# Sign units stored from ScalarE's queue, quantized rows stored a block earlier, layer norm 2 statistics taken along with the adds, and the last rows written in two halves

## The chip, the cores and the metric

The kernel runs on all 8 cores of one Trainium2 chip, one batch element per core, without communication between cores. The time is that of the slowest core, in microseconds (us) on the device. Engines: PE is TensorE, ACT is ScalarE, DVE is VectorE, POOL is GpSimd; SP only issues DMAs. ACT and POOL issue DMAs too, each into a queue of its own.

## The reference, cut to what matters

```
x: [8, 2048, 2048] f32, one [2048, 2048] per core
q, k, v, b = x@Wq, x@Wk, x@Wv, sigmoid(x@Wb)       # 16 heads of 128
attn  = linear attention, causal, in chunks: o = tril(q k^T) u + S q,  u = b*v
h     = layernorm(x + attn @ Wo)
xq    = quantize(rms_norm(h))                       # integers times a row scale
g, u  = silu(xq @ sign(W_g).T), xq @ sign(W_u).T    # W_g, W_u: [8192, 2048]
y     = layernorm(h + (g*u) @ sign(W_d).T)          # W_d: [2048, 8192]
```

## The kernel before, in words

**Stage A, projections (16 blocks m).** A block m is one head group (4 heads) by one quarter of the rows. PE makes 16 groups of 16 matmuls per block: for w = 0 to 3 (q, k, beta, v) and j = 0 to 3 a group into PSUM bank `pr[j]`. ACT empties the groups of w = 0, 1, 2 (L492, L494, L496), DVE those of w = 3. A group (w, j) may only start when the group (w-1, j), four groups earlier, has been emptied (L606). Between the groups stand small matmuls of the attention scan of the block before.

**The sign strips, beside it.** The three FFN weights come in as 192 strips of 1 MB f32. ACT loads strip i+2 on its own queue (L455) after it has taken the sign of strip i to fp8 (L472). Two strips make a unit n, in one of two buffers `s8[n % 2]`. Units come in twelves (one expert, 1/8 of the hidden size): the first eight hold gate and up weights, for which POOL makes four sums in the buffer (L258 to L263; the products of the FFN use seven operand tiles instead of eight), the last four hold down weights and need none. Then the unit is stored to DRAM (`w8g`, 896 KB, L266; `w8d`, 512 KB, L253) by a DMA that POOL issues, on the queue on which POOL also loads all weights of the attention (`wa`, L244, four DMAs each) and x (L237). ACT's sign of unit n waits until the unit n-2 has left the buffer (L462). 76 strips are due in stage A, at a pace that `strips_due` sets by the groups emptied: one about every second group while w is 0, 1 or 2. The other 116 are taken during the FFN.

**Stage B, output projection, layer norm 1, quantization (16 row blocks b of 128).** PE multiplies by Wo (L684), DVE adds x (L838) and takes the statistics, ACT normalizes (L513) and rounds (L527, L533), PE transposes the rounded rows of block b-2 (L699), DVE copies them out of PSUM (L877, `evac_xq`). Rows of blocks 8 to 15 go to DRAM from four buffers `xqs`, so that block 10 waits for the store of block 8, 11 for 9, 14 for 12, 15 for 13 (L876). SP's program per block is: store h of block b (L319), load x of block b+2 (L315), and, from b = 11, store the rows of block b-3 (L325). At b = 9 SP shares the row scales through DRAM and waits for them (`share_is`), at b = 10 it loads the first two FFN weight tiles (L353).

**Stage C, FFN.** Two passes (1024 rows each) over 8 experts; q counts the expert in a pass, qq runs from 0 to 15 over both. Per expert PE runs 8 quads (i = 0 to 7, seven products of 8 matmuls each, L752) and then the down projection, 8 row blocks tb by 4 column groups dg (L778). SP loads the tile of quad n three quads ahead into a ring of 3 (`load_gu`); `load_wd`, the four down tiles, stood at i = 2 of each expert. DVE adds each down group into `acc` (L1004). In the last expert of a pass the sums of a row block are complete; layer norm 2 follows: DVE bn_stats over four quarters (L820), bn_aggr (L822), ACT a square root (L539), DVE two small operations (L826, L828), ACT the scaling (L545), SP the store (L370). For pass 0 this lies in the quads of qq = 8, for pass 1 in the last down projection.

Of the kernel before, what the change touches and what calls it, by code (L numbers as in the profile page):

```python
# [41 lines left out]
def build():  # L42
# [23 lines left out]
    with stack:  # L66
# [163 lines left out]
        def gpsimd_program(e):  # L230
# [16 lines left out]
            def unit(n):  # L247

                s = s8[n % 2]
                ei, r = n // 12, n % 12  # L250
                e.wait_ge(a_sg, 2 * n + 2)
                if r >= 8:
                    e.dma_start(w8d[ei * 4 + r - 8], s[:, 0:4096].bitcast(BF16),  # L253
                                ).then_inc(s_so[n % 2], 16)
                    return
                a11, a21, a12, a22, s1, s2, s4 = (s[:, i * 1024:(i + 1) * 1024] for i in range(7))
# [20 lines left out]
            for m in range(1, NM):  # L277
                for w in range(4):
                    while units < strips_due(m, min(w * 4 + 3, 11)) // 2:
                        unit(units)  # L280
                        units += 1
# [9 lines left out]
            for n in range(units, NUNIT):  # L291
                unit(n)


        def sync_program(e):
# [102 lines left out]
            for b in range(NB):  # L398
# [16 lines left out]
            for b in (13, 14, 15):  # L415
                store_xq(b)
            for ps in range(2):
                for q in range(NE):
                    qq = ps * NE + q
                    for i in range(8):  # L420
# [3 lines left out]
                        if i == 2:  # L424
                            load_wd(qq)
                        if qq == 0:
                            load_acc(0, i)
                        if qq == NE and i >= 2:
                            store_y(0, i - 2)
                        if qq == NE and i >= 3:  # L430
                            load_acc(1, i - 3)
                    if qq == NE:
                        store_y(0, 6)
                        load_acc(1, 5)
# [11 lines left out]
            for tb in range(8):  # L446
                store_y(1, tb)
            for tb in range(8):
                e.wait_ge(s_y[tb], 32)


        def scalar_program(e):
# [3 lines left out]

            def sign_strip(i):
# [26 lines left out]
            for m in range(NM):  # L484
                par = m % 2
                for w in range(3):
                    for j in range(4):
# [7 lines left out]
                        else:  # L495
                            e.activation(u_sb[par][:, cs], bank[:, :], AF.Sigmoid).then_inc(a_b, 1)  # L496
                        if m:
# [594 lines left out]
```

## Time and profile before

| what | value |
|---|---|
| runs (3) | 3756.27, 3995.6, 4238.48 us; median 3995.6 |
| profiled execution, its own time | 3763.77 us |
| its span on the slowest core (core 5) | 3762.2 us |
| spans of the 8 cores | 3741.9 to 3762.2 us |
| granted TensorE clock, mean of each core | 0.988 to 0.991 |
| stage A (first steady matmul to the start of the output projection) | about 54 to 1060 us |
| stage B | about 1060 to 1299 us |
| stage C | 1299 us to the end; last matmul near 3751 us |

A profile has 1.6 us more outside its span than in it (3763.77 against 3762.2). In the views, a row of a timeline gives start, length, engine, line, operation, tiles and count, and in brackets how long the engine stood idle just before and for what. Lines are those of the kernel before.

### The profile page before, as it was taken

The page shows a single profiled execution, that of the slowest core. Times are in us where ns is not written, and L with a number is a line of the kernel's source. Part 1 is how long each engine was busy: PE and PEld are TensorE (multiplying, and loading weights), DVE is VectorE, ACT ScalarE, POOL GpSimd, SP SyncE. Part 2 cuts the span into 40 slices and gives each one's busy share as a digit, 9 for nine tenths or more (in the row PEclk, how much of TensorE's full clock was granted, in tenths as well). Part 3 has the DMA queues.
Part 4 walks back from the last instruction along what each step waited for, and adds up shares of the span by engine and source line. Part 5 has one row for each costly group of instructions (what it writes and reads, how often), then busy time and mean ns, then how long its engine had stood idle before and what let it go on. Part 6 is the DMA issues. An engine that isn't in the chain of part 4 may idle for free.

```text
span 3762.2 us, 48265 instructions; the slowest of 8 cores (3741.9 to 3762.2 us)
## 1 busy us (share of the span) xinstructions
PE 3645.0 (97%) x17888; PEld 1691.7 (45%) x17888; DVE 1595.5 (42%) x2408; ACT 849.7 (23%) x892; POOL 613.9 (16%) x454
## 2 busy tenths in 40 slices
PE   6979999999999899999999999999999999999998
PEld 2434444444444344444444444444444444444443
DVE  0111121211166654444544445457444454454546
ACT  0222322222234412223223323304001010010012
POOL 1331341250200004142332314100000000000000
PEclk9989999999999999999999999999999999999999
DMA  9789578487534556766666667535322021120222
GB/s 177 194 227 226 199 195 228 175 221 204 147 140 164 179 205 212 237 223 211 235 233 214 227 209 249 182 106 193 117 72 81 31 91 62 40 91 30 82 72 90
DMA packets 103107, 608.33 MB, mean 162 GB/s; under 512 B 13408, under 2 KB 13536, under 8 KB 67040
## 3 DMA queue, kind: packets, MB, share of 16 engines
q1 hardware_dynamic: 47296, 277.90, 21.5%
q10 hardware_dynamic: 27648, 201.34, 17.0%
q0 software_dynamic: 27936, 126.01, 13.7%
q8 instruction: 150, 2.46, 0.3%
q14 instruction: 77, 0.63, 0.1%
HBM read 525.66 MB, written 130.03 MB: 174 GB/s over the span
## 4 chain that ended last, share of the span: by engine, by line
PE 89%; DMA 7%; ACT 1%; DVE 1%; POOL 1%; issue 1%; DVEq 0%; SPq 0%; ACTq 0%; POOLq 0%
PE pr L752 20%; PE pb L752 20%; PE pb L778 12%; PE pr L778 12%; PE pr L616 10%; PE pr L611 10%; PE pr L684 4%; DMA w8g<-s 3%; DMA w<-wa 1%; DMA w8d<-s 1%; DMA sxq<-xqs 1%; DMA sh<-xin 1%; DMA sis<-iscol 0%; ACT s L472 0%; PE pb L658 0%
## 5 line engine op out<-in xcount | busy, mean ns | idle before, releaser
L616 PE MATMUL pr<-w,xt 128*128 128x512 bf16 x2048 | 461.9, 385 | 44.5 <-ACT u L496 44.5
L611 PE MATMUL pr<-xt,w 128*128 128x512 bf16 x2048 | 456.8, 381 | 37.0 <-DMA w<-wa 37.0
L752 PE MATMUL pr<-xq,gu 128*128 128x512 f16 x2048 | 476.5, 381 | 10.1 <-DVE pr L931 4.9
L752 PE MATMUL pb<-xq,gu 128*128 128x512 f16 x2048 | 475.0, 380 | 2.7 <-DVE xqs L877 2.4
L472 ACT ACTIVATE s<-stripf 128x2048 fp8e4<-128x2048 f32 x192 | 366.1, 1907 | 413.4 <-PE pr L778 138.4
L778 PE MATMUL pr<-wd,p 128*128 128x512 fp8e4 x2048 | 452.5, 379 | 0.0
L778 PE MATMUL pb<-wd,p 128*128 128x512 fp8e4 x2048 | 452.5, 379 | 0.0
L752 PE MATMUL pb<-sum_t,gu 128*128 128x512 f16 x1536 | 352.6, 379 | 0.3 <-DVE u L919 0.3
L752 PE MATMUL pr<-sum_t,gu 128*128 128x512 f16 x1536 | 352.7, 379 | 0.0
L616 PEld LDWEIGHTS pr<-w,xt 128*128 128x128 bf16 x2048 | 200.2, 99 | 280.0 <-issue 58.2
L611 PEld LDWEIGHTS pr<-xt,w 128*128 128x128 bf16 x2048 | 198.5, 98 | 268.6 <-issue 44.4
L752 PEld LDWEIGHTS pr<-xq,gu 128*128 128x128 fp8e4 x2048 | 200.8, 98 | 253.9 <-issue 14.5
L752 PEld LDWEIGHTS pb<-xq,gu 128*128 128x128 fp8e4 x2048 | 200.6, 98 | 246.0 <-issue 6.8
L778 PEld LDWEIGHTS pr<-wd,p 128*128 128x128 bf16 x2048 | 200.4, 98 | 241.6
L778 PEld LDWEIGHTS pb<-wd,p 128*128 128x128 bf16 x2048 | 200.4, 98 | 241.6
L258 POOL TENSOR_TENSOR s<-s 128x1024 fp8e4<-128x1024 fp8e4 x64 | 127.8, 1997 | 1085.5 <-ACT s L472 1085.5
L1004 DVE SCALAR_TENSOR_TENSOR acc<-pb,iscol,acc 128x512 f32<-128x512 f32 x256 | 191.0, 750 | 229.2 <-PE pb L778 229.2
L1004 DVE SCALAR_TENSOR_TENSOR acc<-pr,iscol,acc 128x512 f32<-128x512 f32 x256 | 191.3, 750 | 221.8 <-PE pr L778 221.7
L481 ACT ACTIVATE p<-pr 128x512 f32<-128x512 f32 x64 | 38.2, 597 | 1047.6 <-PE pr L752 1047.6
L569 ACT ACTIVATE p<-pr 128x512 bf16<-128x512 f32 x256 | 152.9, 597 | 530.4 <-DVE pr L899 530.4
L684 PE MATMUL pr<-w,ot 128*128 128x512 bf16 x1024 | 227.4, 382 | 10.4 <-DVE xin L838 10.2
L752 PEld LDWEIGHTS pr<-sum_t,gu 128*128 128x128 fp8e4 x1536 | 150.4, 98 | 181.5 <-issue 0.8
(80 smaller groups left out, 2562.7 us busy)
## 6 DMA issues: line engine op xcount, KB each, us to landing
stripf<-wf ACTq DMA_DIRECT2D x192, 1024.0 KB, 7.0
gu<-w8g SPq DMA_DIRECT2D x128, 896.0 KB, 4.7
w8g<-s POOLq DMA_DIRECT2D x64, 896.0 KB, 7.8
w<-wa POOLq DMA_DIRECT2D x80, 512.0 KB, 39.2
wd<-w8d SPq DMA_DIRECT2D x64, 512.0 KB, 8.1
xt<-sx SPq DMA_DIRECT2D x12, 2048.0 KB, 13.7
w8d<-s POOLq DMA_DIRECT2D x32, 512.0 KB, 8.3
xin<-x SPq DMA_DIRECT2D x16, 1024.0 KB, 6.0
```

The costliest lines, as they stand in the source:

```text
L258: e.tensor_tensor(s1, a21, a22, op=ALU.add, saturate=False).then_inc(g_s[0], 1)
L472: e.activation(out, src, AF.Sign, saturate=False).then_inc(a_sg, 1)
L481: e.activation(p1_sb[:, :], ffn_bank(n % 2, 0)[:, :], AF.Identity).then_inc(a_p1, 1)
L569: e.activation(p_sb[:, fc * 1024 + th * 512:fc * 1024 + (th + 1) * 512], ffn_bank(0, k)[:, :], AF.Silu).then_inc(a_silu, 1)
L611: mm = e.matmul(pr[j][:, :], wbuf[blk % 6][:, j * 2048 + dc * 128:j * 2048 + (dc + 1) * 128], xt[par][:, dc * 512:(dc + 1) * 512], start=( ...
L616: mm = e.matmul(pr[j][:, :], xt[par][:, dc * 512 + j * 128:dc * 512 + (j + 1) * 128], wbuf[blk % 6][:, dc * 512:(dc + 1) * 512], start=(dc ...
L684: mm = e.matmul(pr[dg][:, :], ot[t % 2][:, fc * 512 + (b % 4) * 128:fc * 512 + (b % 4 + 1) * 128], wbuf[wo_slot(dg)][:, fc * 512:(fc + 1) ...
L752: mm = e.matmul(ffn_bank(is_u, k)[:, :].rearrange("p (b s) -> p b s", b=4), w[:, a * 1024 + d * 128:a * 1024 + (d + 1) * 128], x[:, :].rea ...
L778: mm = e.matmul(down_bank(tb, dg)[:, :], p_sb[:, kc * 1024 + tb * 128:kc * 1024 + (tb + 1) * 128], wd_w[dg][:, kc * 512:(kc + 1) * 512], s ...
L1004: e.scalar_tensor_tensor(acc[tb][:, cs], down_bank(tb, dg)[:, :], iscol[:, ps * 8 + tb:ps * 8 + tb + 1], acc[tb][:, cs], op0=ALU.mult, op1 ...
```

## The change

1. The store of a unit is issued by ACT, on ACT's queue, in front of the sign of the next unit's first strip (`store_unit`); POOL keeps only the four sums. The second strip of a unit no longer waits for the buffer.
2. SP stores the quantized rows of block b-2 right behind the store of h of block b, so each goes out one block earlier and ahead of the load of x.
3. SP loads the down tiles at i = 5 instead of i = 2 of each expert; stores of y and reloads of `acc` in qq = 8 come one quad earlier.
4. Layer norm 2 of pass 0: three quarters of the statistics at the head of quad i, the fourth, the aggregate and the scale inside it, row block i in quad i. Pass 1: each quarter right behind its add.
5. The last row block is scaled and written in two halves.

```diff
--- before.py
+++ after.py
@@ gpsimd_program
-            def unit(n):
+            def sums(n):
+                ei, r = n // 12, n % 12
+                if r >= 8:
+                    return
                 e.wait_ge(a_sg, 2 * n + 2)
...
                 e.tensor_tensor(s4, a12, s2, op=ALU.subtract, saturate=False).then_inc(g_s[3], 1)
-                e.wait_ge(g_s[2], done)
-                e.wait_ge(g_s[3], done)
-                e.dma_start(w8g[ei * 8 + r], s[:, :].bitcast(BF16)).then_inc(s_so[n % 2], 16)
@@ sync_program
                 store_h(b)
+                if b >= 10:
+                    store_xq(b - 2)
                 if b + 2 < NB:
                     load_xin(b + 2)
                 if b == 9:
                     share_is(0)
-                if b >= 11:
-                    store_xq(b - 3)
...
-            for b in (13, 14, 15):
-                store_xq(b)
+            store_xq(14)
+            store_xq(15)
...
-                        if i == 2:
+                        if i == 5:
                             load_wd(qq)
...
-            for tb in range(8):
+            for tb in range(7):
                 store_y(1, tb)
+            for i in range(2):
+                e.wait_ge(a_y, 16 + i)
+                cs = slice(i * 1024, (i + 1) * 1024)
+                e.dma_start(y_h[S - 128:S, cs], acc[7][:, cs]).then_inc(s_y[7], 16)
@@ scalar_program
+            def store_unit(n):
+                ei, r = n // 12, n % 12
+                if r < 8:
+                    e.wait_ge(g_s[2], ei * 8 + r + 1)
+                    e.wait_ge(g_s[3], ei * 8 + r + 1)
+                    e.dma_start(w8g[ei * 8 + r], s8[n % 2][:, :].bitcast(BF16),
+                                ).then_inc(s_so[n % 2], 16)
...
             def sign_strip(i):
                 n, half = i // 2, i % 2
                 s = s8[n % 2]
+                if half == 0 and n and 2 * n != NSA:
+                    store_unit(n - 1)
                 e.wait_ge(s_si[half], 16 * (n + 1))
-                if n >= 2:
+                if n >= 2 and half == 0:
                     e.wait_ge(s_so[n % 2], 16 * (n // 2))
@@ vector_program
+            def ln2_part(n, i):
+                c = 40 * (n % 2)
+                e.bn_stats(stats[:, c + i * 6:c + (i + 1) * 6], acc[n % 8][:, i * 512:(i + 1) * 512])
...
                             acc[tb][:, cs], op0=ALU.mult, op1=ALU.add).then_inc(v_acc, 1)
+                        if qq == 2 * NE - 1:
+                            e.drain()
+                            ln2_part(8 + tb, dg)
...
                     if qq == 2 * NE - 1:
-                        ln2_stats(8 + tb)
+                        ln2_var(8 + tb)
                         ln2_scale(8 + tb)
```

What the change makes of the order on three engines follows. ACT in the third projection block, from the evacuations of q on (`q_51`, `k_53` and `u_55` are the three evacuated tiles, `stripf` a strip, `s_0` and `s_1` the two unit buffers); before:

```order
L492 ACTIVATE q_51<-pr 128x512 x2
L472 ACTIVATE s_1_64<-stripf_61 128x2x1024
L455 DMA stripf_61<-wf 128x2048
L494 ACTIVATE k_53<-pr 128x512 x2
L472 ACTIVATE s_1_64<-stripf_62 128x2x1024
```

and after:

```order
L504 ACTIVATE q_51<-pr 128x512 x2
L460 DMA w8g<-s_0_63 128x3584
L484 ACTIVATE s_1_64<-stripf_61 128x2x1024
L453 DMA stripf_61<-wf 128x2048
L506 ACTIVATE k_53<-pr 128x512 x2
L484 ACTIVATE s_1_64<-stripf_62 128x2x1024
```

The store of a unit now stands on ACT between the evacuations, ahead of the next unit's first sign and of the next strip's load in the same queue.

SP from block 9 on (`sis` and `isbc` are the shared scales, `sh` the stored h, `xin` the loaded x, `gu` FFN tiles, `sxq` the stored quantized rows); before:

```order
L332 DMA sis<-iscol 128x8x1
L337 DMA isbc<-sis 128x1024
L319 DMA sh<-xin_72 128x2048
L315 DMA xin_72<-x 128x2048
L353 DMA gu_104<-w8g 128x3584
L353 DMA gu_105<-w8g 128x3584
L319 DMA sh<-xin_73 128x2048
L315 DMA xin_73<-x 128x2048
L325 DMA sxq<-xqs_77 128x1024 x2
```

and after:

```order
L327 DMA sis<-iscol 128x8x1
L332 DMA isbc<-sis 128x1024
L314 DMA sh<-xin_72 128x2048
L320 DMA sxq<-xqs_77 128x1024 x2
L310 DMA xin_72<-x 128x2048
L348 DMA gu_104<-w8g 128x3584
L348 DMA gu_105<-w8g 128x3584
L314 DMA sh<-xin_73 128x2048
L320 DMA sxq<-xqs_78 128x1024 x2
L310 DMA xin_73<-x 128x2048
```

The rows of block 8 (`xqs_77`) go out ahead of the load of x for block 12 instead of behind that for block 13; the sharing of the scales has not moved.

DVE at the very end, the last row block (`acc_95`); before:

```order
L1004 SCALAR_TENSOR_TENSOR acc_95<-pb,iscol,acc_95 128x512 x4
L820 BN_STATS stats<-acc_95 128x6 x4
L822 BN_AGGR stats<-stats 128x2
L826 RECIPROCAL stats<-stats 128x1
L828 TENSOR_SCALAR stats<-stats 128x1
```

and after, from the last add on:

```order
L1036 SCALAR_TENSOR_TENSOR acc_95<-pb,iscol,acc_95 128x512
L931 BN_STATS stats<-acc_95 128x6
L936 BN_AGGR stats<-stats 128x2
L853 RECIPROCAL stats<-stats 128x1
L855 TENSOR_SCALAR stats<-stats 128x1
```

Three of the four statistics now stand between the adds, each behind a drain.

## Rows read from the trace of the kernel before

**Rows 1.** The waits, whole span: who waited for whom, us in total, times, longest.

```profile
ACT s L472 <- PE pr L778: 138.4, 26, 11.3
...
ACT s L472 <- DMA w8g<-s: 103.0, 7, 32.9
...
PE pr L616 <- ACT u L496: 44.5, 4, 22.1
...
PE pr L684 <- DVE xin L838: 10.2, 2, 8.2
...
PE pr L752 <- DVE pr L931: 4.9, 1, 4.9
```

**Rows 2.** The timeline of PE in stage A.

```profile
186.44 7.07 PE L616 MATMUL pr<-w,xt 128*128 128x512 bf16 x32
...
223.60 9.35 PE L616 MATMUL pr<-w,xt 128*128 128x512 bf16 x32 [22.06 <-ACT u L496]
...
857.18 9.99 PE L616 MATMUL pr<-w,xt 128*128 128x512 bf16 x32 [6.87 <-ACT u L496]
```

**Rows 3.** The timeline of POOL before the first of these stalls.

```profile
158.91 4.25 POOL L244 DMA_DIRECT2D w<-wa  x8
166.30 2.00 POOL L258 TENSOR_TENSOR s<-s 128x1024 fp8e4<-128x1024 fp8e4 x1 [3.14 <-ACT s L472]
...
174.94 0.59 POOL L266 DMA_DIRECT2D w8g<-s  x1 [0.57 <-POOL s L263]
```

**Rows 4.** The timeline of ACT at the first stall and ahead of the second.

```profile
171.60 1.90 ACT L472 ACTIVATE s<-stripf 128x2048 fp8e4<-128x2048 f32 x1
...
220.44 1.91 ACT L472 ACTIVATE s<-stripf 128x2048 fp8e4<-128x2048 f32 x1 [32.92 <-DMA w8g<-s]
...
325.47 1.91 ACT L472 ACTIVATE s<-stripf 128x2048 fp8e4<-128x2048 f32 x1 [2.25 <-DMA stripf<-wf]
...
333.00 1.91 ACT L472 ACTIVATE s<-stripf 128x2048 fp8e4<-128x2048 f32 x1 [2.43 <-DMA stripf<-wf]
```

**Rows 5.** The tile `stripf` from 166 to 174 us: two strip loads, issue to landing.

```profile
DMA to landing us min/median/max: 17.2/17.4/17.6
```

**Rows 6.** Windows, all of stage A: length, busy us of each engine, clock, DMA share, GB/s.

```profile
54.00:1060.00 1006.00, 961.47 (x5288) 469.85 (x5287) 183.05 (x310) 249.67 (x264) 265.94 (x214) 0.97 0.74 199
```

**Rows 7.** The timeline of DVE where stage B runs into stage C.

```profile
1259.48 1.29 DVE L877 CAST xqs<-pb 128x1024 f16<-128x1024 bf16 x2 [9.93 <-DMA sxq<-xqs]
...
1266.14 2.47 DVE L838 TENSOR_TENSOR xin<-xin,pr 128x512 f32<-128x512 f32 x4
...
1315.07 1.29 DVE L877 CAST xqs<-pb 128x1024 f16<-128x1024 bf16 x2 [4.46 <-DMA sxq<-xqs]
```

**Rows 8.** The timeline of PE there, and in the eighth expert.

```profile
1266.96 16.80 PE L684 MATMUL pr<-w,ot 128*128 128x512 bf16 x64 [8.22 <-DVE xin L838]
...
1317.29 3.46 PE L752 MATMUL pr<-xq,gu 128*128 128x512 f16 x8 [4.95 <-DVE pr L931]
...
1327.48 5.22 PE L752 MATMUL pb<-xq,gu 128*128 128x512 f16 x16 [2.38 <-DVE xqs L877]
...
2453.45 3.33 PE L752 MATMUL pr<-xq,gu 128*128 128x512 f16 x8 [3.60 <-DMA gu<-w8g]
```

**Rows 9.** The timeline of SP: the last `load_wd` of pass 0; the load of x for block 13.

```profile
1251.52 0.33 SPq L315 DMA_DIRECT2D xin<-x  x1
...
2414.18 33.51 SPq L365 DMA_DIRECT2D wd<-w8d  x4
```

**Rows 10.** The timeline of DVE over the last row blocks.

```profile
3744.36 0.75 DVE L1004 SCALAR_TENSOR_TENSOR acc<-pr,iscol,acc 128x512 f32<-128x512 f32 x1 [0.34 <-PE pr L778]
...
3751.27 0.75 DVE L1004 SCALAR_TENSOR_TENSOR acc<-pb,iscol,acc 128x512 f32<-128x512 f32 x1 [0.34 <-PE pb L778]
3752.11 2.47 DVE L820 BATCH_NORM_STATS2 stats<-acc 128x6 f32<-128x512 f32 x4
...
3755.65 0.21 DVE L828 TENSOR_SCALAR stats<-stats 128x1 f32<-128x1 f32 x1
```

More of the change, by code:

```diff
@@ L245, in load_w @@
                                 ).then_inc(s_w[i % 6] if i else s_w0[c], 16)
-            def unit(n):
-                s = s8[n % 2]
+            def sums(n):
                 ei, r = n // 12, n % 12
+                if r >= 8:
+                    return
                 e.wait_ge(a_sg, 2 * n + 2)
[L252 to L256, printed above, removed]
+                a11, a21, a12, a22, s1, s2, s4 = (
+                    s8[n % 2][:, i * 1024:(i + 1) * 1024] for i in range(7))
                 done = ei * 8 + r + 1
@@ L279, in gpsimd_program @@
                     while units < strips_due(m, min(w * 4 + 3, 11)) // 2:
-                        unit(units)
+                        sums(units)
                         units += 1
@@ L291, in gpsimd_program @@
             for n in range(units, NUNIT):
-                unit(n)
+                sums(n)
         def sync_program(e):
@@ L496, in scalar_program @@
                             e.activation(u_sb[par][:, cs], bank[:, :], AF.Sigmoid).then_inc(a_b, 1)
+                        if m == NM - 1 and w == 0 and j == 3:
+                            store_unit(NSA // 2 - 1)
                         if m:
@@ L556, in scalar_program @@
                         copy_p1(n)
-                    late = [t for t in range(8) if qq == NE and i and max(t - 1, 0) == i - 1]
-                    for tb in late:
-                        ln2_sd(tb)
+                    if qq == NE:
+                        ln2_sd(i)
                     if not is_u:
@@ L573, in scalar_program @@
                                 strips += 1
+                                if strips == NSTRIP:
+                                    store_unit(NUNIT - 1)
+                            if k == 1 and qq == NE:
+                                ln2_y(i)
                     else:
@@ L578, in scalar_program @@
                                 strips += 1
-                    for tb in late:
-                        ln2_y(tb)
+                                if strips == NSTRIP:
+                                    store_unit(NUNIT - 1)
+                        if qq == NE:
+                            ln2_y(i)
                 for tb in range(8):
@@ L585, in scalar_program @@
                         strips += 1
-            for tb in range(8):
+                        if strips == NSTRIP:
+                            store_unit(NUNIT - 1)
+            for tb in range(7):
                 ln2_sd(8 + tb)
                 ln2_y(8 + tb)
+            ln2_sd(15)
+            e.wait_ge(v_nmr2, 16)
+            for i in range(2):
+                cs = slice(i * 1024, (i + 1) * 1024)
+                e.activation(acc[7][:, cs], acc[7][:, cs], AF.Identity,
+                             bias=stats[:, 68:69], scale=stats[:, 67:68]).then_inc(a_y, 1)
         def tensor_program(e):
@@ L911, in quad @@
                 b0, b1, b2, b3 = (ffn_bank(is_u, k) for k in range(4))
+                if qq == NE:
+                    for part in range(3):
+                        ln2_part(i, part)
                 e.wait_ge(t_gu, 7 * n + 2)
@@ L919, in quad @@
                 e.tensor_tensor(u3_sb[:, :], b2[:, :], u2_sb[:, :], op=ALU.add).then_inc(v_u3, 1)
-                if qq == NE and i:
-                    for tb in range(8):
-                        if max(tb - 1, 0) == i - 1:
-                            ln2_scale(tb)
+                if qq == NE:
+                    ln2_part(i, 3)
+                    ln2_var(i)
                 e.wait_ge(t_gu, 7 * n + 4)
@@ L933, in quad @@
                 quad_final(qq, i, 1)
+                if qq == NE:
+                    ln2_scale(i)
                 e.wait_ge(t_gu, 7 * n + 6)
@@ L992, in vector_program @@
                     quad(qq, i)
-                    if qq == NE:
-                        for tb in range(8):
-                            if max(tb - 1, 0) == i:
-                                ln2_stats(tb)
                 for tb in range(8):
```

21 lines of the change are left out of this document (13 added, 8 removed).

## The prediction, made before the changed kernel ran

> **What bounds the kernel.** I read the waits first, since PE is busy 961.5 of the 1006 us of stage A [rows 6] and nearly without a gap afterwards: nothing can be gained except where PE waits, in the clock that a wait costs, and behind the last matmul. The list of waits [rows 1] gives the places: 44.5 us in four stalls on ACT's evacuation L496, 10.2 us on the x adds of stage B, 4.9 us on DVE at the start of stage C. The same list shows ACT itself held 103 us by "DMA w8g<-s", the store of a sign unit.
>
> The timelines join the two. At 158.91 POOL issues the last eight of twelve loads of x and weights, and at 174.94 the store of a unit, into the same queue [rows 3]. ACT's next sign into that buffer starts at 220.44, after 32.92 us of waiting for this store [rows 4]: the store took 45 us for 0.92 MB. The two strips that ACT loaded at the same time on its own queue, 1.05 MB each, landed in 17.2 to 17.6 us [rows 5]. So what is slow is not a transfer as such but a place behind 6 MB of POOL's loads. Behind the waiting sign, in ACT's program order, stand the evacuations of beta, and PE stands still for 22.06 us [rows 2]. The first and the last of the four stalls are shown. After each the next 32 matmuls take longer than the 7.07 us of the undisturbed row, 9.35 and 9.99 in the two shown, and 9.9 us are lost so in all four. The clock is the reason: over stage A 0.97 of full speed was granted [rows 6].
>
> **The change part by part**, against the profiled execution's 3763.8 us (span 3762.2 and 1.6 outside). The median of the runs shown, 3995.6, is 6% above it, the lowest, 3756.3, 0.2% below; nothing in the change bears on that spread, and the forecast is for an execution like the profiled one.
>
> *Store by ACT.* It takes the store from behind POOL's loads: 44.5 + 9.9 = -54.4 us. It adds three things on ACT. First the wait for POOL's sums: four sums take 8.1 us (166.30 to 174.4, [rows 3]), and the next sign comes 7.4 us after the last one began (166.30 less the sign's 1.9, then 171.60 [rows 4]), so ACT waits some 3 us per unit, with evacuations queued behind it. Second the issue, 0.3 us as for a DMA of SP [rows 9]. Third, the store now shares a ring with the strips. What PE bears: beta's first group ends at 186.44 + 3.5 = 189.9 and is needed only at 201.5, when PE is ready for its bank again (223.60 - 22.06, [rows 2]). Of these 11.6 us the sign and the evacuation take 2.5, so a wait of ACT up to 9 us costs PE nothing. The 3 us are hidden by that.
>
> The ring is the unknown. The second stall's neighbourhood shows ACT waiting for two strips in turn, landing at 325.47 and 333.00 [rows 4], so 1.05 MB in 7.5 us, 139 GB/s beside POOL's loads. A store behind two strips is 3.0 MB: 21.7 us; it is waited for two strips (14.7 us) later; ACT waits 7 us, less than 9. That gives a price of 0. The other end is the lone strip of rows 5, 1.05 MB in 17.6 us, 60 GB/s: 3.0 MB take 50 us, ACT waits 35, PE 26 in each of the four places, and all of the 54 us come back. I take +6, near the end that two strips in flight show, for one burst in which the ring lags a little and costs some clock: -54.4 + 6 = -48.4.
>
> The second strip of a unit loses a wait that had always been met by the first; nothing. In stage C no load shares POOL's queue, and the 58 units left there cost ACT their 3 us too. ACT stands idle for 5.3 us on average before a sign in the down projections, waiting for PE (138.4 us, 26 times, [rows 1]), and that hides them; I cost it at nothing. Uncovered, it would be up to 58 x 3 = 174 us, but ACT would have to be late at every quad.
>
> A rule stands against this part. The Trainium skill (Trainium Kernel Development and Optimization, Key Constraints) says that DMAs issued from SP, ACT and POOL run on the same 16 engines and interleave, and that issuing from several engines saves only issue time. By it the store would be as slow as before and the term 0. Rows 3 to 5 speak against it where a queue is backed up: at the same moment 0.92 MB took 45 us in one queue and 1.05 MB 17 us in another. The skill's page DMA: Bandwidth & Descriptors (Queues, rings and completion order) has the finer rule, that each queue's ring is consumed in order and the engines go round the rings; the trace agrees with that.
>
> *Quantized rows a block earlier.* SP's sharing of the scales at b = 9 stays. After it DVE's copy of block 10 waits 9.93 us for the store of block 8 [rows 7], because that store stands behind the load of x at 1251.52 [rows 9]; the adds of block 13 start at 1266.14, and PE waits 8.22 us and runs its next 64 matmuls in 16.8 instead of 14 us [rows 8]. The store now goes out a block earlier and that copy doesn't wait. What is late next is the x of block 13: issued at 1251.52 behind the store of h of block 11, 1 MB, 7.5 us at the rate of rows 4, so there at 1259, when PE has just become ready (1266.96 - 8.22 = 1258.7). I leave 2 us of the 8.2 and no clock loss: -9. The load of x for block 12 now has the 0.5 MB store ahead of it in SP's queue, and PE already waits 2 us for that block (10.2 - 8.2, [rows 1]): +1. At the start of stage C two more copies wait, one of them 4.46 us [rows 7]; PE loses 4.95 and 2.38, and 1.7 us of clock behind each [rows 8]: 10.7. Stored a block earlier, both buffers are free long before; but DVE still has the copy and the last scales in its order, so I leave 1.7: -9. Together -17; between -5, if x or h is as late as the copy was, and -23.
>
> *Down tiles at i = 5.* SP sat 33.5 us in the last `load_wd` of pass 0, waiting for the last unit, and the tiles of the next quads queued behind it [rows 9]; PE waited 3.60 and took 1.7 us more for the following products [rows 8]: -5.3. Three quads later the unit is stored, and two quads, 24 us, remain for a load of a few us. What was hidden by five quads is now hidden by two.
>
> *Layer norm 2, pass 0.* The same operations in another order of a quad of 12 us (56 matmuls at 7.07/32); PE stood still for DVE nowhere else [rows 1, 8], so 0, within 1 us either way.
>
> *Layer norm 2, pass 1, and the halves.* In the tail rows of before DVE adds for 0.75 us when the last group ends, then takes four statistics, 2.47 us, and is through at 3755.86 [rows 10]. With three of them done earlier, 1.8 us go. But DVE was just able to follow: PE delivers a row block in 6.9 us (3744.36 to 3751.27). A block now costs DVE four adds of 0.75, four drains of 0.09 (3752.02 to 3752.11), four statistics of 0.62 and the 1.28 us after them (3754.58 to 3755.86): 7.1 us. Adds back to back used to overlap; with a drain and a statistic between they can't. So DVE falls behind by 0.2 us per block, 1.4 us over seven, and more in the first one, where ACT still has to load the table of the square root; I let it start its last add 2.2 us late. The halves shorten the last transfer, of which I have no row; I take half a microsecond. -1.8 + 2.2 - 0.5 = 0; between -2.5 and +2.
>
> Sum: -48.4 - 17 - 5.3 + 0 = -70.7, so 3693 us, 1.9% less. A measurement of this kernel can tell about 2% from no change.
>
> **Rivals.**
> 1. *All of it goes*: no new stall in stage A (-54.4), -23 in stage B, -5.3, -2.5: 3679 us, 2.3% less. For it: the 9 us of slack against a wait of 7. Against it: PE would then have to meet no new wait anywhere, and the next waits are close in both stages.
> 2. *Stage A gains nothing*: the bytes stay the same, and one queue for strips and stores is as slow as the lone strip of rows 5: 3763.8 - 17 - 5.3 = 3741 us, 0.6% less. Against it: the spacing of 139 GB/s. The first rule of the Trainium skill above would end here too.
> 3. *ACT's ring becomes the bound* (the other side). A block of stage A takes PE 60 us (961.5/16, [rows 6]) and takes in 5.5 strips; with its share of stores a strip is 1.5 MB, so 8.3 MB per block. The ring must carry 139 GB/s wherever POOL's loads go beside it, exactly what rows 4 show; below that, all evacuations of a block fall behind. At the 60 GB/s of rows 5 a block takes 138 us, 78 more; in the four places where POOL loads, one block each: 4 x 78 - 54 - 22 = +236, 4000 us. At 100 GB/s: 83 us, +23 each, 4 x 23 - 76 = +16, 3780. It is slower by over 2% from some 85 GB/s down (38 us more in each of the four). Against it: POOL's ring loses what ACT's gains, and w = 3, a quarter of each block, has no strips, so the ring catches up.
> 4. *The change doesn't do what it says*: the store waits so long for POOL's sums that POOL's loads still decide. Against it: POOL's loads are issued in microseconds (eight in 4.25, [rows 3]). Within 2%, near 3750.
>
> **How the numbers follow.** My forecast 0.57; rival 1 0.32; rivals 2 and 4 0.07; rival 3 0.04. The forecast is the likeliest case, 3693. The range goes from rival 1 with every bound taken, 3675, up to rivals 2 and 4, 3745; outside are rival 3 and a little on both sides. Faster by over 2% (below 3688.5): rival 1 and a little of the forecast's own spread, 0.34. Slower 0.04. The same 0.62.
>
> **What would show it.** PE's wait on L496's successor under 6 us in all and "ACT sign <- DMA w8g" gone or of a few us; ACT waiting some 3 us per unit for POOL's last sum; the store landing in under 22 us in ACT's queue. In stage B no copy of DVE waiting for "sxq", PE waiting 2 to 3 us for the adds of blocks 12 and 13. No wait of PE on a gu tile in the eighth expert. In the last row blocks DVE's adds starting ever later behind PE. The forecast is wrong if strips land over 20 us beside POOL's loads, if a wait of PE on L611 for weights appears in stage A, or if the time is above 3745.

## The result: 1.6% less, and the profile after

The ratio of the changed kernel's time to the time before is 0.9841, with a 95% interval of 0.9812 to 0.9869: 1.6% less, between 1.3 and 1.9. The forecast was 3693 against 3763.8 us, a ratio of 0.9812, 1.9% less, and "within 2%" was its likeliest class. The profiled execution took 3698.9 us. (The raw median of four executions, 3854.7 us, lies outside the predicted range of 3675 to 3745, because in two of the four, at 4046 and 4011 us, the cores of one die were granted a clock of only 0.90 to 0.91; the ratio leaves such executions out for both kernels.)

Where the 64.9 us between the two profiled spans (core 5 before, 3762.2; core 0 after, 3697.3) went, by the timeline of PE of each:

| stretch of PE | before | after | difference | forecast |
|---|---|---|---|---|
| start to the first steady matmul | 53.8 | 53.5 | -0.3 | 0 |
| stage A, to the first 64 matmuls of block 2 in stage B | 1025.8 | 982.3 | -43.5 | -48.4 |
| stage B, to the first matmul of stage C | 219.6 | 214.3 | -5.2 | -8 |
| stage C, first two quads | 38.5 | 29.1 | -9.4 | -9 |
| rest of stage C, to the last matmul's end | 2413.5 | 2407.1 | -6.3 | -5.3 |
| behind the last matmul | 11.07 | 10.96 | -0.1 | 0 |

The waits of the changed kernel (total us, times, longest):

```profile
ACT s L484 <- POOL s L261: 177.4, 33, 9.1
ACT s L484 <- DMA stripf<-wf: 134.2, 24, 14.4
...
PE pr L711 <- DVE xin L865: 6.0, 1, 6.0
...
PE pr L643 <- ACT u L508: 3.7, 3, 2.6
PE pr L643 <- ACT k L506: 3.4, 1, 3.4
```

Against [rows 1], ACT's 103 us for the store of a unit are gone. In their place ACT waits for POOL's last sum, 177.4 us in 33 waits, and more than before for strips. PE's 44.5 us on ACT have become 7.1.

PE and ACT at the first stall, of the changed kernel (timelines):

```profile
201.66 7.07 PE L643 MATMUL pr<-w,xt 128*128 128x512 bf16 x31
...
253.44 5.09 PE L643 MATMUL pr<-w,xt 128*128 128x512 bf16 x16 [3.38 <-ACT k L506]
...
272.58 5.30 PE L643 MATMUL pr<-w,xt 128*128 128x512 bf16 x16 [2.58 <-ACT u L508]
```

```profile
174.74 0.33 ACTq L460 DMA_DIRECT2D w8g<-s  x1
175.23 1.91 ACT L484 ACTIVATE s<-stripf 128x2048 fp8e4<-128x2048 f32 x1 [3.25 <-POOL s L261]
...
250.28 1.91 ACT L484 ACTIVATE s<-stripf 128x2048 fp8e4<-128x2048 f32 x1 [14.45 <-DMA stripf<-wf]
...
269.14 1.91 ACT L484 ACTIVATE s<-stripf 128x2048 fp8e4<-128x2048 f32 x1 [7.20 <-POOL s L261]
```

The place where PE stood for 22.06 us until 223.6 [rows 2] is now passed without a stop, at 201.66. A new and smaller stop stands at 253 to 272 us, on all eight cores (2.6 to 6.3 us each). It has two parts. Ahead of 253 ACT sits for a strip. Ahead of 272 it sits for POOL's last sum, 7.2 us on every core: the strip before was late, so its sign, and the sums that need it, were late too. At the third and fourth of the old places, now near 574 and 814 us, stops of 0.4 to 2.3 us stay on most cores, where 4 to 9 us stood. The landings show why the strip is late; first the store of 174.74, then the strips issued at 222.90 and 230.13 (issue to landing):

```profile
DMA to landing us min/median/max: 15.4/15.4/15.4
...
DMA to landing us min/median/max: 27.2/27.7/28.2
```

The store took 45 us in POOL's queue [rows 3, 4] and takes 15.4 in ACT's, beside the same loads. The two strips take 27 to 28 us, where [rows 5] had 17. Windows of stage A and of the crowded stretch (length, busy us of each engine, clock, DMA share, GB/s):

```profile
54.00:1016.00 962.00, 949.60 (x5186) 467.95 (x5287) 183.00 (x310) 251.82 (x264) 244.67 (x176) 0.99 0.77 208
160.00:260.00 100.00, 96.04 (x526) 47.28 (x535) 17.46 (x30) 27.54 (x28) 35.27 (x23) 0.98 1.01 254
```

The clock of stage A is 0.99 against 0.97 [rows 6]. Between 160 and 260 us all 16 DMA engines are full (share 1.01).

Stage B and the start of stage C, by PE:

```profile
1203.68 16.28 PE L711 MATMUL pr<-w,ot 128*128 128x512 bf16 x62 [5.96 <-DVE xin L865]
...
1263.63 1.89 PE L779 MATMUL pr<-xq,gu 128*128 128x512 f16 x8 [0.38 <-DVE pr L966]
...
1270.58 3.61 PE L779 MATMUL pb<-xq,gu 128*128 128x512 f16 x16 [0.72 <-DVE xqs L904]
```

The 4.95 and 2.38 us of [rows 8] are 0.38 and 0.72, and the next rows run at full pace. The 8.22 us before block 13 are gone, but 5.96 us before block 12 have come. SP in that place, and in the last `load_wd` of pass 0:

```profile
1165.16 0.38 SPq L327 DMA_DIRECT2D sis<-iscol  x1
1186.37 0.33 SPq L332 DMA_DIRECT2D isbc<-sis  x1
1186.78 0.39 SPq L314 DMA_DIRECT2D sh<-xin  x1
...
1194.91 0.33 SPq L310 DMA_DIRECT2D xin<-x  x1
...
2391.91 2.07 SPq L360 DMA_DIRECT2D wd<-w8d  x4
```

The `load_wd` that held SP 33.5 us [rows 9] takes 2.07. In stage B, SP stands 21.2 us for its 4 KB of scales to land, then stores h of block 10, waits for that (8 us), and only then loads x of block 12. DVE for that x, and over the last row blocks:

```profile
1202.47 2.48 DVE L865 TENSOR_TENSOR xin<-xin,pr 128x512 f32<-128x512 f32 x4 [7.87 <-DMA xin<-x]
...
3677.64 0.74 DVE L1036 SCALAR_TENSOR_TENSOR acc<-pr,iscol,acc 128x512 f32<-128x512 f32 x1
...
3684.68 0.74 DVE L1036 SCALAR_TENSOR_TENSOR acc<-pb,iscol,acc 128x512 f32<-128x512 f32 x1
...
3688.99 0.73 DVE L1036 SCALAR_TENSOR_TENSOR acc<-pb,iscol,acc 128x512 f32<-128x512 f32 x1
3689.82 0.69 DVE L931 BATCH_NORM_STATS2 stats<-acc 128x6 f32<-128x512 f32 x1
...
3691.58 0.21 DVE L855 TENSOR_SCALAR stats<-stats 128x1 f32<-128x1 f32 x1
```

A row block takes DVE 7.04 us (3677.64 to 3684.68) and PE 6.91. PE ends at 3686.35; DVE's last add starts 2.64 us later. Before, it started at 3751.27 [rows 10], 0.1 us after PE's end at 3751.16. From the start of that add to the end of DVE's last operation it now takes 2.80 us instead of 4.59, and from there to the end 5.5 instead of 6.4.

### The profile page after: what moved, and what is told of

Its sections match the earlier page's. It is cut to its first block, busy times and chain, and to the rows that moved or that the text cites. A ratio compares the mean times of both kernels' runs of the same rounds, so it can differ in the third digit from the quotient of the medians.

```text
span 3697.3 us, 48066 instructions; the slowest of 8 cores (3688.3 to 3697.3 us)
## 1 busy us (share of the span) xinstructions
PE 3626.6 (98%) x17762; PEld 1689.1 (46%) x17888; DVE 1595.9 (43%) x2408; ACT 856.6 (23%) x895; POOL 560.6 (15%) x358
## 4 chain that ended last, share of the span: by engine, by line
PE 92%; DMA 4%; DVEq 1%; DVE 1%; ACT 1%; issue 1%; POOL 0%; ACTq 0%; SPq 0%; POOLq 0%
PE pb L779 21%; PE pr L779 21%; PE pr L805 11%; PE pb L805 11%; PE pr L643 11%; PE pr L638 11%; PE pr L711 5%; DMA stripf<-wf 2%; DMA w<-wa 1%; DVEq L1041 1%; DMA sis<-iscol 1%; PE pb L685 0%; PE pb L662 0%; PE pb L666 0%; PE pb L688 0%
## 5 line engine op out<-in xcount | busy, mean ns | idle before, releaser
L484 ACT ACTIVATE s<-stripf 128x2048 fp8e4<-128x2048 f32 x192 | 366.5, 1909 | 510.2 <-POOL s L261 177.4
L643 PE MATMUL pr<-w,xt 128*128 128x512 bf16 x1997 | 450.8, 381 | 9.7 <-ACT u L508 3.7
L779 PEld LDWEIGHTS pb<-sum_t,gu 128*128 128x128 fp8e4 x1536 | 150.3, 98 | 181.2
```

The source lines that it names most:

```text
L484: e.activation(out, src, AF.Sign, saturate=False).then_inc(a_sg, 1)
L643: mm = e.matmul(pr[j][:, :], xt[par][:, dc * 512 + j * 128:dc * 512 + (j + 1) * 128], wbuf[blk % 6][:, dc * 512:(dc + 1) * 512], start=(dc ...
L779: mm = e.matmul(ffn_bank(is_u, k)[:, :].rearrange("p (b s) -> p b s", b=4), w[:, a * 1024 + d * 128:a * 1024 + (d + 1) * 128], x[:, :].rea ...
```

## The experiments

Two questions were open. Do the gains belong to the parts that the prediction gave them to? And what lies behind the new stop in stage A, the wait for block 12 and the tail that gained nothing? The table holds the medians over the eight cores of each run's profiled execution, in us, by the stretches above. "Stop" is PE's wait for ACT or weights between 235 and 290 us, mean of the cores. Ratios are to the kernel before; where none stands, one execution alone can be compared.

| run | stage A | stop | stage B | C start | rest | tail | ratio [95%] |
|---|---|---|---|---|---|---|---|
| before | 1021.8 | | 219.6 | 35.3 | 2410.6 | 11.1 | 1 |
| changed | 980.1 | 4.7 | 211.7 | 29.1 | 2407.1 | 11.0 | 0.9841 [0.9812, 0.9869] |
| e1_store_alone | 982.2 | 4.7 | 220.3 | 36.7 | 2410.0 | 11.1 | 0.9899 [0.9882, 0.9917] |
| e2_store_undone | 1022.9 | | 210.9 | 29.1 | 2407.1 | 11.0 | 0.9946 [0.9927, 0.9966] |
| e6_loads_later | 1010.6 | | 219.5 | 34.5 | 2410.6 | 11.1 | |
| e5_strip_first | 992.4 | 7.1 | 213.2 | 29.1 | 2407.1 | 11.0 | |
| e8_reload_late | 979.1 | 3.3 | 211.6 | 29.1 | 2407.1 | 11.0 | |
| e10_loads_later | 985.1 | 6.7 | 212.4 | 29.1 | 2407.1 | 11.1 | |
| e14_both_late | 984.1 | 0.0 | 213.9 | 29.1 | 2407.1 | 11.2 | 0.9832 [0.9793, 0.9870] |
| e3_share_split | 982.7 | 5.8 | 207.0 | 29.1 | 2407.1 | 11.1 | |
| e4_last_block | 980.9 | 3.3 | 210.9 | 29.1 | 2407.1 | 10.4 | 0.9906 [0.9880, 0.9932] |
| e7_all | 993.2 | 7.2 | 207.3 | 29.1 | 2407.1 | 10.4 | 0.9878 [0.9846, 0.9910] |
| e11_best | 985.1 | 5.7 | 207.8 | 29.1 | 2407.1 | 10.4 | 0.9832 [0.9812, 0.9852] |
| e13_best | 980.1 | 4.5 | 206.7 | 29.1 | 2407.1 | 10.4 | 0.9815 [0.9798, 0.9831] |
| e15_best | 982.0 | 0.0 | 207.4 | 29.1 | 2407.1 | 10.5 | 0.9839 [0.9802, 0.9876] |
| e12_again (the changed kernel) | 984.7 | 6.1 | 212.5 | 29.1 | 2407.1 | 11.0 | 0.9841 [0.9823, 0.9859] |
| e16_again (the changed kernel) | 983.6 | 5.8 | 213.8 | 29.1 | 2407.1 | 11.0 | 0.9831 [0.9792, 0.9871] |

The changed kernel itself gave 980 to 985 in stage A and 212 to 214 in stage B in three executions, so a few us there are told apart at best on one chip: e3, e5 and e7 ran on one, e8, e10, e11 and e12 on another, e14, e15 and e16 on a third.

**e1_store_alone**: the kernel before with the first part of the diff only.

```diff
-            def unit(n):
+            def sums(n):
...
-                e.dma_start(w8g[ei * 8 + r], s[:, :].bitcast(BF16)).then_inc(s_so[n % 2], 16)
...
+                if half == 0 and n and 2 * n != NSA:
+                    store_unit(n - 1)
```

> The kernel before, with the store of the sign units by ACT as the only edit. Theory (the gain of stage A is the store's alone, and the other edits act elsewhere): stage A takes about 982 us as in the changed kernel instead of 1026, with the small stop at 253 us, and the other stretches are those of before within 3 us, so about 3764 - 44 = 3720. Rival (the other edits help to clear stage A, or the store alone also shifts stages B and C): stage A over 990, or the rest off by more than 5 us.

Four of its six executions took 3717.9 to 3724.8 us, beside 3720 expected. Stage A takes 982.2 us, and no other stretch differs from before by more than 1.4. The waits of PE:

```profile
PE pr L701 <- DVE xin L855: 9.3, 2, 6.6
PE pr L633 <- ACT u L505: 7.2, 3, 2.9
...
PE pr L769 <- DVE pr L948: 5.0, 1, 5.0
PE pr L633 <- ACT k L503: 4.0, 1, 4.0
PE pr L769 <- DMA gu<-w8g: 3.8, 1, 3.8
```

The x adds, the start of stage C and the `gu` tile wait as in [rows 1, 8]; of the stalls of stage A three stops of at most 2.9 us are left, and the new stop on `k` is there. The store of 174.88 us lands in 15.3 us, with POOL's loads where they were and the engines as full as before. From 160 to 220 us, before and here:

```profile
160.00:220.00 60.00, 41.54 (x237) 20.55 (x235) 6.93 (x12) 10.18 (x11) 20.19 (x16) 0.87 1.02 223
```

```profile
160.00:220.00 60.00, 60.00 (x339) 29.65 (x338) 11.81 (x20) 16.28 (x17) 27.45 (x19) 1.00 1.02 231
```

So the queue alone made the difference of 45 us to 15. The store alone gives 1.0% of the 1.6.

**e2_store_undone**: the changed kernel with that part taken back (the same lines, the other way round).

> The changed kernel with the units stored by POOL again. Theory (parts add up): stage A is back at about 1026 us with its four long stops, while the 5 us of stage B, the 9 us at the start of stage C and the 6 us of its rest stay gained: about 3764 - 21 = 3743. Rival (the gains behind stage A come from the store too, by an ACT queue that ran ahead): the stretches behind stage A take what they took before, about 3760.

Three of its four executions took 3739.1 to 3741.8 us, beside 3743 expected; the fourth, the profiled one, took 3756.7, with stage A at 1043 and 1036 us on cores 6 and 7 and 1016 to 1026 on the others. The median of stage A is back at 1022.9, and everything behind it keeps its gain. Core 0:

```profile
PE pr L626 <- ACT u L499: 45.0, 4, 22.2
...
PE pr L694 <- DVE xin L848: 2.0, 1, 2.0
```

The parts add up: 1.01% + 0.54% = 1.55%.

**e6_loads_later**: the kernel before, two weight blocks loaded later; POOL still stores.

```diff
+                    if m == 2 and w == 3:
+                        load_w(4)
+                    elif m == 3 and w == 0:
+                        load_w(5)
                 if m == 1:
                     load_x(3)
-                    load_w(4)
-                    load_w(5)
```

> The kernel before, with POOL's loads of weight blocks 4 and 5 issued four to five windows later; POOL still stores the units. Theory (a store waits for its place behind the loads in POOL's queue): the first long stop, 22 us on PE at 186, falls to under 8 us or goes, the store at about 175 lands in under 25 us instead of 45, and the stop moves to where the loads now stand. Rival (the 16 engines as a whole are the bound, whatever the queue): the stop keeps its 22 us within 5, and the store lands as late.

The store issued at 175.95 us, from the same queue as before (tile view of `w8g`, issue to landing), and PE:

```profile
DMA to landing us min/median/max: 20.0/20.0/20.0
```

```profile
312.56 9.66 PE L618 MATMUL pr<-w,xt 128*128 128x512 bf16 x32 [5.65 <-DMA w<-wa]
...
351.89 8.78 PE L618 MATMUL pr<-w,xt 128*128 128x512 bf16 x32 [11.37 <-ACT u L498]
```

PE passes the place of the 22 us stall without a stop, on all eight cores. The queue wasn't changed, only what stood in it ahead of the store, and 45 us became 20. The stalls at the other bursts of loads stay (351.89 and two more), and weights come late at 312.56. The loads that moved also left the engines emptier (a share of 0.88 from 160 to 220 us, where it was 1.02), so this run alone doesn't part the queue from the load. With e1, where the share stayed at 1.02, it shows that the store's place in its queue made the first stall.

**e5_strip_first**: the changed kernel, the store behind the next strip's sign and load.

```diff
-                if half == 0 and n and 2 * n != NSA:
-                    store_unit(n - 1)
                 e.wait_ge(s_si[half], 16 * (n + 1))
...
                     load_strip(i + 2)
+                if half == 0 and n and 2 * n != NSA:
+                    store_unit(n - 1)
```

> The changed kernel with each store of a unit issued behind the next strip's sign and load on ACT, no longer ahead of them. Theory A (ACT's own ring: a strip's load lands behind the store issued just ahead of it): the strips issued at 223 and 230 land in under 22 us instead of 27 and 28, and PE's stop at 253 to 272 (7 us) falls to 2 or less. Theory B (all 16 engines are full from 160 to 260 us, by POOL's loads of weights and SP's reload of x too): the strips still land in 25 us or more and the stop stays within 2 us of what it was, or another one of its size stands near.

The first of the two strips lands in 19.4 us, the second in 26.9, so a part of theory A holds; but ACT and PE of core 1 stand longer than without the edit (timelines of the two):

```profile
255.62 1.91 ACT L482 ACTIVATE s<-stripf 128x2048 fp8e4<-128x2048 f32 x1 [18.39 <-DMA w8g<-s]
```

```profile
259.26 6.24 PE L643 MATMUL pr<-w,xt 128*128 128x512 bf16 x16 [7.80 <-ACT k L506]
```

What the strip gained the store lost (30.9 us to its landing), and the sign after next needs the store. Further stops of 1.7 to 5.7 us follow on every core up to 620 us, and stage A takes 992.4, beside 982.7 of e3, which has the change's order on the same chip. The change's order, store first, is the better one in this one execution of each.

**e8_reload_late, e10_loads_later, e14_both_late**: three ways to move other transfers, each on the changed kernel. e10 has the lines of e6. e8, and what e14 adds to it:

```diff
-                    e.wait_ge(t_proj, 16 * m)
+                    e.wait_ge(t_proj, 16 * m + (8 if m == 3 else 0))
```

```diff
-                if m < NT:
+                if m < 3:
...
+                if m == 3:
+                    e.wait_ge(s_x[m % 2], 64 * (m // 2 + 1))
+                    e.dma_start(sx[m], xt[m % 2][:, :]).then_inc(s_xsp[m % 2], 16)
```

> The changed kernel with SP's reload of x for block 4 (2 MB, needed at 287 us) issued eight projection windows later, at about 253 us instead of 219. Theory A (SP's spill and reload, which the change brought 24 us forward, crowd the strips): the strips issued at 223 and 230 land in under 23 us instead of 27 and 28, PE's stop at 253 to 272 (median of the cores 6 us) falls to 2 or less, stage A to about 974 from 980. Theory B (POOL's 4 MB of weights for the next head group, issued at 159 and still landing at 250, do it): the stop keeps at least 4 us.

> The changed kernel with POOL's loads of weight blocks 4 and 5 (4 MB, needed from 288 us) issued later, near 210 and 240 us instead of 161. Theory B (these 4 MB, issued ahead of need, hold the rings full until 260): the stop at 253 to 272 falls to 2 us or less, stage A to about 973 from 980, with no new wait for weights. Theory A (SP's reload does it): the stop stays over 4 us, or grows, since the loads now fall together with the reload.

> The changed kernel with both of SP's transfers of x at 218 us (spill of block 3, reload for block 4, 2 MB each) issued at about 247 us, the reload first. Theory A (SP's 4 MB at 218 us are what crowds the strips): the strips issued at 223 and 230 land in 15 to 20 us on all eight cores, as those from 166 to 206 us do, and PE's stop at 253 to 272 falls from 6 us (mean of the cores) to under 1.5; if the 4 MB then meet the strips of 250 to 290 us, a stop of up to 4 us appears there or the reload comes late for block 4 at 287 us. Rival (POOL's loads and the ring's own stores fill the engines whether SP moves anything or not): the strips still take over 24 us on some cores, the stop stays over 3 us in the mean.

e10: the stop stays at 4.9 to 9.9 us on every core, so theory B's forecast fails. But these loads, now issued near 208 and 238 us, land among the strips themselves; a run with POOL's 4 MB out of the whole stretch isn't there, so it isn't shown that they have no part in it. e8: the two strips land faster on five cores, where the stop falls to 0.7 to 2.0, and hardly on cores 0, 4 and 6, where it stays near 6; why these three differ stays open. Stage A takes 979.1, beside 984.7 of e12 on the same chip, in one execution of each. Core 5, then core 0:

```profile
DMA to landing us min/median/max: 18.9/20.7/22.5
```

```profile
DMA to landing us min/median/max: 25.0/26.1/27.2
```

e14 takes the stop away. With the spill moved too, the strips land in 12.6 to 18.6 us on all eight cores and the stop is gone on all eight. Core 1: the landings, PE's stop further on, and a window:

```profile
DMA to landing us min/median/max: 14.4/16.4/18.5
```

```profile
328.10 9.59 PE L646 MATMUL pr<-w,xt 128*128 128x512 bf16 x32 [4.86 <-DMA w<-wa]
```

```profile
160.00:290.00 130.00, 130.00 (x729) 64.03 (x728) 24.64 (x42) 38.18 (x39) 60.80 (x49) 1.00 1.00 245
```

PE is without a gap from 160 to 290 us, and then stops near 326 for weights, which come in time there in the changed kernel: on every core it waits 2.0 to 6.8 us between 290 and 450 us. Stage A takes 984.1, against 983.6 of the changed kernel (e16) on the same chip. So without SP's 4 MB at 218 us the stop doesn't occur, and moving both of them only moved the wait: the engines are full for that whole stretch. Theory A's forecast of the landings holds; that the wait would come back on POOL's weights it didn't foresee.

**e3_share_split**: the changed kernel, the scales stored at block 9 as now and fetched at block 12.

```diff
                 if b == 9:
-                    share_is(0)
+                    put_is(0)
+                if b == 12:
+                    get_is(0)
```

> The changed kernel with SP storing the scales of the first half at block 9 as now, but fetching them back at block 12, so that SP does not stand for the store's landing (21 us) ahead of the load of x of block 12. Theory: PE's wait for x of block 12 (5.96 us at 1204) and the 0.6 us that the clock lost with it go, stage B takes 207 to 210 us instead of 214, and the start of stage C stays at 29. Rival (x of block 12 comes late by its buffer or by the engines): the wait stays over 4 us; or the later fetch makes the start of stage C late by 5 us or more.

SP and PE of core 5:

```profile
1162.25 0.38 SPq L330 DMA_DIRECT2D sis<-iscol  x1
1171.42 0.33 SPq L314 DMA_DIRECT2D sh<-xin  x1
...
1212.66 0.38 SPq L337 DMA_DIRECT2D isbc<-sis  x1
```

```profile
1194.65 13.98 PE L718 MATMUL pr<-w,ot 128*128 128x512 bf16 x64
```

SP goes on to h without standing for the scales. PE's waits for x adds in stage B fall from 2.4 to 6.0 us per core to 0 to 3.5, stage B takes 207.0 us, beside 213.2 of e5 on the same chip, and the start of stage C stays at 29.1. The theory holds on six cores; two keep 3.2 and 3.5 us.

**e4_last_block**: the changed kernel, statistics along with the adds in the last row block only.

```diff
-                        if qq == 2 * NE - 1:
+                        if qq == 2 * NE - 1 and tb == 7:
                             e.drain()
                             ln2_part(8 + tb, dg)
```

> The changed kernel with the statistics of layer norm 2 taken along with the adds in the last row block only; blocks 0 to 6 take them in one batch behind their adds, as before. Theory (a drain behind each add makes DVE lag PE row block by row block, 7.03 against 6.91 us, and so eats what the last block gains): from the last matmul to the end takes about 8.5 us instead of 10.95, all else unchanged, a ratio to the changed kernel of 0.9994. Rival (the last block's own chain of add, drain, statistics and store is the whole tail): 10.5 to 11.2 us.

The tail is 10.4 us, not 8.5; three cores have 10.7 to 10.9. DVE of core 1, whose PE ends at 3684.90:

```profile
3682.61 0.74 DVE L1036 SCALAR_TENSOR_TENSOR acc<-pb,iscol,acc 128x512 f32<-128x512 f32 x1
...
3686.93 0.73 DVE L1036 SCALAR_TENSOR_TENSOR acc<-pb,iscol,acc 128x512 f32<-128x512 f32 x1
```

The lag of the earlier blocks is gone, and the last add is still 2.0 us late. DVE is free for the last block only 2.3 us before PE's end, since it first finishes block 6; three rounds of add, drain and statistic take 4.3 us from there. My theory that the lag builds up block by block explains 0.6 us of the 2.4 that I expected. (The ratio of this run is above the changed kernel's; in the profiled execution cores 6 and 7 took 1006 us in stage A at a mean clock of 0.988 with no more waits than the other six, so I read the tail from it and not the time.)

**e7_all, e11_best, e13_best, e15_best**: e3 and e4 with, in this order, e5, e10, e8 and e14.

> The changed kernel with the three edits together: the store behind the next strip's load, the scales fetched at block 12, and the statistics along with the adds in the last row block only. If each of them does what its theory says: 7 + 3 us less in stage A, 5 less in stage B and 2 less in the tail, some 3682 to 3686, a ratio to the changed kernel of 0.996. If none does: 3698 within 3.

> The changed kernel with the scales fetched at block 12, the statistics taken along with the adds in the last row block only, and weight blocks 4 and 5 loaded later. Sum of what the parts showed or should: 5 us in stage B, 0.5 in the tail, 6 in stage A by theory B (0 by theory A): about 3686 (3692 by theory A) beside 3698 of the changed kernel, a ratio to the kernel before of 0.980 (0.982).

> The changed kernel with the three edits that the parts showed to gain: the scales fetched at block 12 (5 us in stage B), the statistics taken along with the adds in the last row block only (0.5 us), and SP's reload of x for block 4 at 253 us (6 us in stage A beside the changed kernel on the same chip). If the parts add: some 11 us below the changed kernel, a ratio to the kernel before of 0.981, stage A 978, stage B 207, tail 10.4 (medians of the cores). If the three compete (the later fetch or reload meets other transfers): 0.983 to 0.984, with one of these stretches as long as in the changed kernel.

> The changed kernel with all edits that gained: both of SP's transfers later as in the run above, the scales fetched at block 12, the statistics taken along with the adds in the last row block only. By theory A: 8 us in stage A, 5 in stage B, 0.5 in the tail, a ratio to the kernel before of 0.980 and to the changed kernel of 0.9965. By the rival: 0.9985 to the changed kernel, from stage B and the tail alone.

> The changed kernel as it is, beside the others on one chip: 3698 within 8, a ratio to the kernel before of 0.984 within 0.003.

> The changed kernel as it is, on the same chip as the two runs above, for the comparison with them: a ratio to the kernel before of 0.984 within 0.003, and a stop of 3 to 9 us on each core at 253 to 272 us.

In all four the 4 to 7 us of stage B and the half us of the tail are there, beside the changed kernel on the same chip or the other two; in stage A each behaves as its part did alone. e13 comes out at the 0.981 that was expected if the parts add, though its interval reaches the 0.983 of the other case. e7, e11 and e15 miss the better one of their forecasts, by what stage A didn't give: e7, expected at 3682 to 3686 us, took 3709.7 at best, and stage A of e15 is 2 us shorter than that of e16 and not 8. e15 is 9 us shorter than e16 in the median span of the cores (3690.5 and 3699.6), but the intervals of all ratios between 0.9815 and 0.9841 overlap: e13 and e15 beat the kernel before, and that they beat the changed kernel isn't shown by the times.

## Where the prediction was right, and which steps failed

*Store by ACT: the mechanism right, the residual too small.* The four stalls, 44.5 us, are down to 7.1 us of smaller stops, and e1 and e2 show alone and in reverse that the store did it. 45 us became 15.3 by the other queue beside the same loads (e1), and 20.0 in the old queue with less ahead of it (e6). The Trainium skill (Trainium Kernel Development and Optimization, Key Constraints) says that issuing DMAs from several engines only saves issue time, since all run on the same 16 engines. The two landings speak against that rule where a queue is backed up. For the bytes as a whole the trace of e14 agrees with it: with the engines' share at 1.00 from 160 to 290 us, another order only chose which transfer was late.

The step that failed is "I take +6". The measured residual is 54.4 - 43.5 = 10.9 us. The term was taken near the end with a price of 0, which stands on "1.05 MB in 7.5 us, 139 GB/s", read from two landings 7.5 us apart. That reading doesn't carry the price: the two strips were issued 7.35 us apart, at 310.17 and 317.52, and each took 15 us (tile `stripf` of the kernel before, from 310 to 318 us):

```profile
DMA to landing us min/median/max: 15.2/15.3/15.3
```

So the spacing repeats that of the issues. The ring kept up in that place, and the rows don't say what it carries beside more. And there was more: the working looked at ACT's ring and POOL's loads, and not at SP: once the first stall is gone, SP's spill and reload of x come 24 us earlier, and meet the burst that the first stall used to let pass. The spill before, and after:

```profile
242.25 0.38 SPq L384 DMA_DIRECT2D sx<-xt  x1
```

```profile
218.03 0.70 SPq L379 DMA_DIRECT2D sx<-xt  x1
```

The question "what is late next" was asked of ACT's queue and not of SP's. The text named strips over 20 us as what would prove it wrong; two came at 27 to 28, and the price was 5 us above the forecast.

A second step failed beside it: ACT's wait for POOL's sums was put at "some 3 us per unit", hidden by 9 us of slack. At 175.23 it is 3.25 us and hidden. Over the whole span it is 177.4 us in 33 waits, 5.4 us each, and at 269.14 it is 7.20 us. The slack was worked out for one place, where strips are in time; here the evacuations came late too, and behind this wait PE stands for 2.58 us at 272.58 in the profiled core, and for 0.7 to 2.6 on five of the eight.

*Quantized rows a block earlier: -14.6 for -17.* No copy of DVE waits for a store, block 13 gained as foreseen and the start of stage C gave 9.4 for 9. The step that failed is "+1" for block 12. I counted the 0.5 MB store ahead of its load in SP's queue, but that load lands in 7.5 us where it took 7.3 before; what makes this x late is that SP stands for the scales, 21.2 us in the profiled core where it was 18.1 before (e3 removes it), then has to wait for h. It costs 5.96 us of wait and 2.3 of clock (16.28 us for what takes 14) in the profiled core; on all cores the waits for x adds are 2.4 to 6.0 us.

*Down tiles at i = 5: -5.3.* The wait of 3.60 us and its clock are gone, and `load_wd` holds SP 2.07 us. Of the 6.3 us of that stretch some 0.5 belong to the next part, and some 0.5 are not traced.

*Layer norm 2, pass 0: 0 forecast, -0.5 measured.* Two waits of PE for DVE of 0.3 us each, at 2555.7 and 2557.9 in the profile before, are gone.

*Pass 1 and the halves: 0 forecast, -0.1 measured.* The terms came near their sizes: DVE's last add starts 2.5 us later than before (2.2 forecast), the chain from that add on is 1.8 us shorter (-1.8 forecast), and what follows is 0.8 shorter (-0.5, which had no row). Wrong was where the lag comes from. It was put down to 0.2 us per block over seven blocks; e4 takes that away and gains 0.6. The rest is the last block's own: three rounds of add, drain and statistic take 4.3 us, and DVE is free for the first of them only 2.3 us before PE ends.

*Rivals.* Rival 1 fell by the stop in stage A, rivals 2 and 4 by e1, and rival 3 because the ring's worst, 25 to 29 us for a strip, lasted for two strips and not for a block.

## What to carry over

Where a transfer is slow, read first what stands ahead of it in its own queue, then whether the 16 engines are full. The first was cured here by another queue; with the engines full, another order only moved the wait (e14). Two landings as far apart as their issues show that a queue kept up there, not what it carries beside other transfers. When a stall is removed, list the transfers of every queue that the stall used to hold back, since they come earlier and meet what the stall had let pass. A chain that ends a kernel shortens only if the engine that runs it is free at its start: look at where that engine ends the block before.

## What I had not expected of the hardware

A store of 4 KB of scales held SP 21.2 us in the profiled core of the changed kernel, 12 us in core 1.

Short stops did not cost clock by their length alone. PE after a stop of 3.25 us in e8 (core 0), and after one of 2.55 us in e11:

```profile
272.92 3.61 PE L643 MATMUL pr<-w,xt 128*128 128x512 bf16 x16 [3.25 <-ACT u L508]
```

```profile
581.03 8.75 PE L652 MATMUL pr<-w,xt 128*128 128x512 bf16 x32 [2.55 <-ACT u L517]
```

The longer one left the next 16 matmuls at full pace (3.61 us, granted clock 1.00, the level of 2.4 GHz). The shorter one cost 1.7 us over the next 32 (8.75 against 7.07): from 581 to 590 us a mean clock of 0.81 was granted, so part of it at 1.2 GHz.
